# A two-layer NCHW network on one core: where the likelihood's difference and mask are computed

**Profile.** The page is one execution under the profiler, slowest core; times in us unless marked ns, Lnnn a source line. Parts: engine busy times, 40 slices in busy tenths (PEclk is TensorE's granted clock), DMA queues, the critical chain, the costliest instruction groups (busy, mean ns, idle before and its releaser), DMA issues. The chain is left out here.

```text
span 10389.2 us, 212247 instructions
## 1 busy us (share of the span) xinstructions
PE 9583.0 (92%) x73648; PEld 4526.8 (44%) x73648; DVE 8890.2 (86%) x8728; ACT 6168.5 (59%) x6368; POOL 1655.5 (16%) x1275
## 2 busy tenths in 40 slices
PE   6999989999899899899997499999999999999999
PEld 3544444444444444444443144444444444444444
DVE  6878878778788788787885699999999999999999
ACT  2434334334333343343341399999999999999998
POOL 0000000000000000000000033333333333333333
PEclk9999989999999999999998799999999999999999
DMA  3235545455455454454446444444444444444444
GB/s 103 66 87 163 148 120 166 125 146 161 123 153 157 120 160 138 133 166 116 135 141 199 133 116 116 118 117 118 115 117 117 116 118 115 114 117 118 117 115 110
DMA packets 720004, 1332.77 MB, mean 128 GB/s; under 512 B 106800, under 2 KB 457152, under 8 KB 719120
## 3 DMA queue, kind: packets, MB, share of 16 engines
q1 hardware_dynamic: 717392, 1322.55, 47.2%
q10 hardware_dynamic: 1792, 0.01, 0.0%
q0 software_dynamic: 64, 0.07, 0.0%
HBM read 817.67 MB, written 504.57 MB: 127 GB/s over the span
## 5 line engine op out<-in xcount | busy, mean ns | idle before, releaser
L1202 DVE SCALAR_TENSOR_TENSOR acc<-pbuf,dwc,acc 128x1024 f32<-128x1024 f32 x3072 | 3716.8, 1280 | 742.3 <-ACT acc L662 738.4
L798 PE MATMUL ps<-t0b,w 64*64 64x456 f32 x10656 | 2263.6, 554 | 358.1 <-ACT t0b L731 239.2
L798 PE MATMUL ps<-zb,w3h 64*64 64x456 f32 x10656 | 2245.0, 554 | 0.0
L798 PE MATMUL ps<-zb,w 64*64 64x456 f32 x10656 | 2218.6, 544 | 0.0
L798 PE MATMUL ps<-t2b,w3t 64*64 64x456 f32 x10656 | 2192.8, 544 | 0.0
L1386 DVE SCALAR_TENSOR_TENSOR zb<-t1b,cur,zb 128x1368 f32<-128x1368 f32 x888 | 1633.8, 1840 | 0.0
L1380 DVE SCALAR_TENSOR_TENSOR zb<-xr,cur,ps 128x1368 f32<-128x1368 f32 x888 | 1450.0, 1633 | 191.0 <-PE ps L798 166.8
L798 PEld LDWEIGHTS ps<-t0b,w 64*64 64x64 f32 x10656 | 828.7, 134 | 1640.3 <-issue 1639.4
L747 ACT ACTIVATE t2b<-ps,cur 128x1368 f32<-128x1368 f32 x888 | 1245.3, 1402 | 383.5 <-PE ps L798 382.3
L731 ACT ACTIVATE t0b<-xr,cur 128x1368 f32<-128x1368 f32 x888 | 1347.7, 1518 | 72.4 <-POOL w3t L553 72.4
L798 PEld LDWEIGHTS ps<-zb,w 64*64 64x64 f32 x10656 | 900.0, 134 | 1082.1 <-issue 1081.1
(11 more groups left out here) (164 smaller groups left out, 10117.3 us busy)
## 6 DMA issues: line engine op xcount, KB each, us to landing
xr<-x_scratch SPq DMA_DIRECT2D x740, 342.0 KB, 4.8
x_scratch<-yxa SPq DMA_DIRECT2D x112, 1536.0 KB, 5.8
x_scratch<-yxb SPq DMA_DIRECT2D x224, 384.0 KB, 7.3
sxa<-in_x_dram SPq DMA_DIRECT2D x128, 512.0 KB, 5.7
v_scratch<-acc SPq DMA_DIRECT2D x512, 128.0 KB, 2.5
yxa<-in_x_dram SPq DMA_DIRECT2D x128, 512.0 KB, 6.6
va<-v_scratch SPq DMA_DIRECT2D x128, 512.0 KB, 7.5
xd<-x_scratch SPq DMA_DIRECT2D x740, 85.5 KB
```

Of the source, the lines that this page charges most:

```text
L798: return nc.tensor.matmul(o, l, r, start=start, stop=stop, **kw)
L1202: nc.vector.scalar_tensor_tensor(out=a, in0=pbuf[:, s, t, dy:dy + RB, dx:dx + W], scalar=dwc[:, t, tap:tap + 1], in1=a, op0=ALU.mult, op1= ...
```

**Starting point.**

- time, median of 3 (lowest, highest): 10375.51 us (10369.8, 10385.45)
- profiled execution, its own time: 10391.02 us
- span of the profiled execution: 10389.2 us
- granted TensorE clock, mean over the span: 0.968
- 7000 to 8000 us (layer 1): PE busy: 942.95 us
- the same 1000 us: VectorE (DVE) busy: 956.60 us
- the same 1000 us: ScalarE (ACT) busy: 914.19 us
- the same 1000 us: GpSimd (POOL) busy: 374.18 us
- `z1` (L1380) over layer 1: idle of VectorE ahead of it: 191.0 us

**Reference program.**

```python
def _L1_conv_ref(x_quant, ...):
    xq = ...                                       # (C, 1, n), from the group norm of x
    lower = _logits_cumulative(xq - 0.5, ms, bs, fs)   # 1-3-3-3-1 filters, tanh between
    upper = _logits_cumulative(xq + 0.5, ms, bs, fs)
    sign = -jnp.sign(lower + upper)
    likelihood = jnp.abs(sigmoid(sign * upper) - sigmoid(sign * lower))
    likelihood = jnp.maximum(likelihood, 1e-6)
    return ...
x = x + _L1_conv_ref(_gn(x), ...)
```

**Patch.**

`fin` leaves the GpSimd program. VectorE gets `fin_dif` behind its first `z1` of a body, for the tile four bodies back, and `fin_mask` behind the `h1` that follows.

```diff
-            def fin(gi, it):
-                m = gi * NIT + it
-                pool.wait_ge(sig_done, m * 2 + 2)
-                ge(pool, lik_done, m)
-                nc.gpsimd.tensor_tensor(dif[:, :], sig[:, 0, :], sig[:, 1, :], ALU.subtract).then_inc(dif_done, 1)
-                pool.wait_ge(dif_done, m + 1)
-                ge(pool, res_all, m)
-                nc.gpsimd.tensor_tensor(lik[:, :], dif[:, :], neq[:, it % 2, :], ALU.mult).then_inc(lik_done, 1)
-
             def group(gi, gp):
...
-                else:
-                    fin(gi - 1, NIT - 1)
                 if not (isinstance(gi, int) and gi == NG - 1):
                     prepare(gi + 1, 1 - gp)
-                for it in range(NIT - 1):
-                    fin(gi, it)
 
             groups(pool, group)
-            fin(NG - 1, NIT - 1)
...
+            def fin_dif(m):
+                dve.wait_ge(sig_done, m * 2 + 2)
+                nc.vector.tensor_tensor(dif[:, :], sig[:, 0, :], sig[:, 1, :], ALU.subtract).then_inc(dif_done, 1)
+
+            def fin_mask(m, s):
+                dve.wait_ge(dif_done, m + 1)
+                nc.vector.tensor_tensor(lik[:, :], dif[:, :], neq[:, s, :], ALU.mult).then_inc(lik_done, 1)
...
                 if w is not None:
                     z1(n, 0, par, it % 3, xr_count(gi, it), w)
+                if w4_ is not None:
+                    fin_dif(n - 4)
                 if w1_ is not None:
                     h1(n - 1, 1, 1 - par, w1_)
+                if w4_ is not None:
+                    fin_mask(n - 4, par)
                 if w2_ is not None:
                     fin_nl(n - 2, w2_)
```

**After the run.** New time over old: 1.0146, so slower.

| | before | after |
|---|---|---|
| time, median (lowest, highest) | 10379.46 us (10369.8, 10385.45) | 10531.58 us (10524.38, 10537.72) |
| ratio to before, 95% interval | | 1.0146 (1.0132 to 1.016) |
| profiled execution: own time, span | 10391.02, 10389.2 us | 10531.48, 10529.4 us |
| granted TensorE clock, mean | 0.968 | 0.971 |

The kernel is 152 us slower; 10,650 us was forecast. Layer 0 is unchanged in the diff, and VectorE's first `z1` of layer 1 starts at 5890.0 us before and at 5885.1 us after, so the loss lies in layer 1.

The account below looks back on a forecast made before the run. The prediction took VectorE to bound layer 1: 1.10 - 0.40 - 0.10 = +0.60 us a body, times 444 = +266 us, about 10,642 us, taken as 10,650 with a small ScalarE delay. The range was 10,590 to 10,715 us.

Parts of the forecast that it names:

- VectorE sets the pace before the change: Layer 1, steady state: VectorE works without a gap, 9.73 us a body; TensorE and ScalarE each have some idle time.
- what hides the cost: Ahead of the second z1, a short wait for TensorE (step 0.70 us, not 0.55): new work hides 0.10 us a body.
- Two operations cost 1.10 us a body: VectorE, layer 1: two added 128x456 operations per tile cost about 0.55 us each, together 1.10 us a body.
- 0.40 us a body come back, as h1 no longer runs beside GpSimd: VectorE's h1, layer 1: mean 1.84 us, 0.20 above undisturbed, twice a body, so 0.40 us is given back.
- A small addition, as the first sigmoid waits for the difference: ScalarE, layer 1: next tile's first sigmoid waits for dif_done, about 1 us later; total taken as 10,650 instead of 10,642.
- The way to the other side: VectorE's plain f32 tensor_tensor at twice the rate, 0.25 us a step: -0.05 us a body, about 10,353 us; faster: chance 0.03.

**Why the forecast had the direction right and the size wrong.**

The words used here: a body is one round of layer 1, in which each engine does one tile's worth of work. VectorE's steps in it are two z1 and two h1 (128x1368), four small ones (nl, two hl, neq) and res, the last step of a tile. A turn is the point where the loop over 12 bodies starts anew. Undisturbed means without GpSimd work beside it.

**Main cause.** The change puts two more operations a tile on VectorE, and VectorE's own work in a body thereby becomes longer than the ring of ScalarE and TensorE that set the pace before. VectorE's steps without any disturbance sum to 9.15 us (two z1 and two h1 at 1.55, four small ones at 0.60, res at 0.55, each to the next start); the ring takes 9.73 us: ScalarE's t2, t1, a sigmoid and t0, then the matmuls that need this t0, up to the next t2. With the difference and the mask, at 0.545 us each, VectorE needs 10.24 us, and 10.24 us is the measured median body. It has no gap left.

**The step that failed: "VectorE sets the pace before the change", and with it what hides the cost.** The forecast let 0.10 us a body hide and put the loop turns at nothing in its sum. VectorE's timeline seemed gapless, but the res of a body was followed by its z1 after 0.70 us instead of 0.55. The forecast saw this short wait for TensorE and did not ask what it means: another engine held the body. With the difference and the mask left out on every engine, and so no such GpSimd work beside VectorE, the kernel took 10369.19 us beside 10370.55 us for the kernel before (ratio 1.000, 0.9991 to 1.001). VectorE had 9.15 us of work in a body of 9.73 us there and nothing was gained. In the kernel before it had 9.15 + 0.41 = 9.56 us, so 0.17 us a body were free. The page of the kernel before pointed to it in part 4: VectorE had 2% of the chain that ended last, TensorE 18% and ScalarE 12%.

**"Two operations cost 1.10 us a body": right.** Each takes 0.62 to 0.63 us, and 0.55 us to the next start.

**"0.40 us a body come back, as h1 no longer runs beside GpSimd": right in size, and shown.** The mean h1 fell from 1.840 to 1.636 us, 0.41 us for two. That the cause is GpSimd, and that it counts once VectorE sets the pace, was shown by giving GpSimd, in the changed kernel, work that nobody needs: with its operation still running for 0.29 us into h1 the kernel took 10566.59 us (ratio 1.0173), with 0.75 us 10730.18 us (1.0345). The median body grew from 10.24 to 10.34 and 10.80 us, by 0.10 and 0.56 us, and the h1 beside it by 0.10 and 0.54 us. For the kernel before, the run without difference and mask shows that the same 0.41 us alone would have bought nothing. The Trainium skill has this rule in the page "SBUF — State Buffer", section "Who interferes with whom": a VectorE instruction with two SBUF inputs contends with a GpSimd instruction that reads SBUF, and one with at most one SBUF input, outside the fast two-port modes, does not. The trace agrees: z1, whose second input is in PSUM, took 1.63 us with a GpSimd operation beside it (z1 from 8022.78, GpSimd from 8023.46, in the run with unneeded work), where h1 took up to 2.53.

**What hides the cost: too small.** A steady body grew by 1.09 - 0.41 - 0.17 = 0.51 us (9.73 to 10.24), where 0.60 was forecast: over 444 bodies 226 us instead of 266. The larger miss is the loop turns, which the sum left out and only the low end of the range named. The bodies at a turn were 3.59 us longer than the median before (38 of them, 136 us) and 1.86 us after (34, 63 us). That gives back 73 us, and 226 - 73 = 153 us, where 152 us was measured. The runs with 7 turns instead of 35 show it without the traces: 94 us gained in the kernel before, 48 us in the changed one, and the difference between the two rose to 193 us.

**Why a turn is cheaper after the change.** The traces show two parts; no run took them apart. First, TensorE stood still for 2.99 us at a turn before and for 1.97 us after, and of that it waits 0.33 and 0.76 us for t0 in any body: 2.66 and 1.21 us are extra. Second, behind 21 of 34 stops before, and 11 of 34 after, the granted clock fell to 0.50 (1.2 GHz), and about 121 and 53 steps of TensorE took 0.76 us instead of 0.38: 1.35 and 0.59 us a turn. The sums, 4.0 and 1.8 us, meet the excess spread over 34 turns (136 / 34 = 4.0 and 63 / 34 = 1.9).

**"A small addition, as the first sigmoid waits for the difference" (8 us): small indeed.** ScalarE waits 1.12 us a body for it, but with two buffers for the sigmoids the median body stayed at 10.24 us and the time was 10509.31 us (ratio 1.0124, interval 1.0107 to 1.0141, against 1.0146, 1.0132 to 1.016). What there is of it lies at the turns.

**The way to the other side** (a plain tensor_tensor at twice the rate of scalar_tensor_tensor) is not there: 0.63 us against 0.62 us for res, of the same shape.

**What to carry to other kernels.**

An engine that is 96% busy and seems gapless need not set the pace. Look at its share of the chain that ended last, then add up its steps undisturbed, compare with the body, and follow the shortest waits (0.15 to 0.5 us, repeated every body) round the other engines; the body is the longest of these sums, and moved work costs only what lies above the present longest. Stops that recur, such as loop turns, cost most when the engine that stops belongs to the longest ring (3.59 us a turn here), and less when it has slack (1.86 us), so a change that moves the limit also changes their price. When work leaves GpSimd, look at what it slowed on VectorE, and at the moment at which it ran, not only at how much it was.

**What the runs showed of the hardware.**

GpSimd against VectorE's h1 (128x1368 f32, both tensors in SBUF; 1.63 us undisturbed), from the traces. "Unneeded work" is the changed kernel with two GpSimd operations a tile that nobody waits for; "later", the same set back by 0.45 us.

| GpSimd's operation still runs after h1's start | h1 | kernel |
|---|---|---|
| 0.23 us | 1.67 us | unneeded work |
| 0.29 | 1.73 | the same |
| 0.61 | 2.05 | before |
| 0.75 | 2.18 | unneeded work, later |
| 0.88 | 2.32 | before |
| 1.08 | 2.53 | before |

Each h1 is 1.63 us plus the remaining time less about 0.19 us: h1 in effect waits for the end. The other way round GpSimd waits: an operation of 1.15 us takes 2.38 us when it begins 0.4 to 0.8 us into an h1. The row of the kernel before with 1.08, GpSimd's and VectorE's timelines:
```profile
8080.34 1.15 POOL L562 TENSOR_TENSOR lik<-dif,neq 128x456 f32<-128x456 f32 x1
```
```profile
8080.41 2.53 DVE L1386 SCALAR_TENSOR_TENSOR zb<-t1b,cur,zb 128x1368 f32<-128x1368 f32 x1
```
The Trainium skill's page "SBUF — State Buffer" calls the port pair that VectorE and GpSimd share an exclusive lock, which the one that starts first keeps for its whole instruction (section "SBUF: two separate sides"). These six rows agree, but for the constant 0.19 us.

The second surprise is the turn of the loop. TensorE stood idle for 1.67 to 4.15 us ahead of its first matmul after it in the kernel before (3.27 us at 8001.99), and the number of stops that wait for nothing the profile shows fell from 37 to 6 when the loop turned 7 times instead of 35. The clock may fall with it: to 0.50 within the stop of 4.15 us, and in the changed kernel 0.8 us into the work behind a stop of 2.00 us (8195.62). It was back at 1.00 (2.4 GHz) 5.0 and 4.4 us after the work had begun. The Trainium skill's page "Runtime: NRT & Kernel Launch", section "Instruction fetch mechanics", says that a taken branch to a target outside the current window forces a fetch before execution can go on. That the stops follow the turns agrees with it; that a fetch is what they wait for, no run here shows.
